# Convolution operands read from two column-shifted, gapless copies of each split grid

## The edit

The high part is made by ScalarE in place of VectorE, as two copies side by side: the 17 rows of each grid with columns 0 to 15, and with columns 1 to 16 (1088 elements a partition for two images, where it was 578). GpSimd subtracts for the left copy's low part and VectorE for the right one's (544 each). A matmul takes copy b and rows a to a+15, 256 adjacent elements of each image. A new semaphore tells that the right low part is made.

```diff
@@ -619,8 +619,8 @@
     with ExitStack() as ctx:
         m = Mem(nc, ctx)
         xin = [m.sb(f"grid_in{i}", [P, CH, GS, GS]) for i in range(RING)]
-        gh = [m.sb(f"grid_hi{i}", [P, 2, GS, GS], F32R) for i in range(RING)]
-        gl = [m.sb(f"grid_lo{i}", [P, 2, GS, GS], F32R) for i in range(RING)]
+        gh = [m.sb(f"grid_hi{i}", [P, 2, 2 * GS, NB], F32R) for i in range(RING)]
+        gl = [m.sb(f"grid_lo{i}", [P, 2, 2 * GS, NB], F32R) for i in range(RING)]
         win = [m.sb(f"window{jj}", [P, KROW]) for jj in range(PARTS)]
         bh = [m.sb(f"band_hi{jj}", [P, 4, DIM, PATCH, PATCH], F32R) for jj in range(PARTS)]
         bl = [m.sb(f"band_lo{jj}", [P, 4, DIM, PATCH, PATCH], F32R) for jj in range(PARTS)]
@@ -635,7 +635,8 @@
         ps_vk = [m.ps(f"ps_vkb{i}") for i in range(2)]
         s_in = [m.sem(f"grid_in{i}_loaded") for i in range(RING)]
         s_gh = m.sem("grid_hi_made")
-        s_gl = m.sem("grid_lo_made")
+        s_gl = m.sem("grid_lo_left_made")
+        s_gr = m.sem("grid_lo_right_made")
         s_win = [m.sem(f"window{jj}_loaded") for jj in range(PARTS)]
         s_bhi = m.sem("bands_hi_made")
         s_band = m.sem("bands_made")
@@ -658,6 +659,17 @@
                               ap=[[PADK, PATCH], [1, PATCH], [1, RWIN]])
                 eng.dma_start(win[jj][i * NPL:(i + 1) * NPL, 0:RWIN], src).then_inc(s_win[jj], 16)
 
+        def columns(s, shift):
+
+            c, half = s // 2, s % 2
+            rows = xin[c % RING][:, 2 * half:2 * half + 2].rearrange("p b y x -> p (b y) x")
+            return rows[:, :, shift:shift + NB]
+
+        def both_columns(s):
+
+            v = columns(s, 0)
+            return bass.AP(tensor=v.tensor, offset=v.offset, ap=[list(v.ap[0]), [1, 2], [GS, 2 * GS], [1, NB]])
+
         def quadrants(jj):
 
             w = win[jj][:].rearrange("p (o u w) -> p o u w", o=DIM, u=PADK)
@@ -674,6 +686,7 @@
                     jj, part = c * CH // n_batch, c % (n_batch // CH)
 
                     sp.wait_ge(s_gl, h * SLOTS + 2 * c + 2)
+                    sp.wait_ge(s_gr, h * SLOTS + 2 * c + 2)
                     row = (h + PART[jj] * HEADS) * DIM
                     src = grid_d[part * CH:(part + 1) * CH, bass.ds(row, DIM), :]
                     sp.dma_start(xin[c % RING][:].rearrange("p b y x -> p b (y x)"),
@@ -707,12 +720,8 @@
 
                     pool.wait_ge(s_gh, h * SLOTS + s + 1)
                     s = s % SLOTS
-                    c, half = s // 2, s % 2
-                    nc.gpsimd.tensor_tensor(
-                        gl[s % RING][:].rearrange("p b y x -> p (b y x)"),
-                        xin[c % RING][:, 2 * half:2 * half + 2].rearrange("p b y x -> p (b y x)"),
-                        gh[s % RING][:].rearrange("p b y x -> p (b y x)").bitcast(F32),
-                        ALU.subtract).then_inc(s_gl, 1)
+                    nc.gpsimd.tensor_tensor(gl[s % RING][:, 0], columns(s, 0), gh[s % RING][:, 0].bitcast(F32),
+                                            ALU.subtract).then_inc(s_gl, 1)
 
                 def body(h, last):
                     for s in range(SLOTS):
@@ -736,16 +745,12 @@
 
             @block.vector
             def _(dve):
-                def grid_hi(h, s):
-
-
-                    dve.wait_ge(s_conv, h * SLOTS + s + 1)
-                    wrap, s = s // SLOTS, s % SLOTS
-                    c, half = s // 2, s % 2
-                    dve.wait_ge(s_in[c % RING], (h + wrap) * (16 * CHUNKS // RING) + 16 * (c // RING + 1))
-                    nc.vector.tensor_copy(gh[s % RING][:].rearrange("p b y x -> p (b y x)"),
-                                          xin[c % RING][:, 2 * half:2 * half + 2].rearrange("p b y x -> p (b y x)")
-                                          ).then_inc(s_gh, 1)
+                def grid_lo(h, s):
+
+                    dve.wait_ge(s_gh, h * SLOTS + s + 1)
+                    s = s % SLOTS
+                    nc.vector.tensor_tensor(gl[s % RING][:, 1], columns(s, 1), gh[s % RING][:, 1].bitcast(F32),
+                                            ALU.subtract).then_inc(s_gr, 1)
 
                 def band_hi(h, jj):
 
@@ -793,7 +798,7 @@
                 def body(h, last):
                     for s in range(SLOTS):
                         if s + 2 < SLOTS or not last:
-                            grid_hi(h, s + 2)
+                            grid_lo(h, s + 2)
 
                         if s == 1:
                             dve.wait_ge(s_conv, h * SLOTS + 3)
@@ -809,12 +814,13 @@
                         if NPAIR + 3 <= s < UNITS + 3:
                             collect(h, s - NPAIR - 3)
 
+                dve.sem_inc(s_gr, 2 * RING)
                 dve.sem_inc(s_tl, 2)
                 dve.sem_inc(s_g, 2)
                 dve.sem_inc(s_ks, 3)
                 band_hi(0, 0)
-                grid_hi(0, 0)
-                grid_hi(0, 1)
+                grid_lo(0, 0)
+                grid_lo(0, 1)
                 band_hi(0, 1)
                 with dve.Fori(0, n_heads - 1) as h:
                     body(h, False)
@@ -822,6 +828,14 @@
 
             @block.scalar
             def _(act):
+                def grid_hi(h, s):
+
+                    act.wait_ge(s_conv, h * SLOTS + s + 1)
+                    wrap, s = s // SLOTS, s % SLOTS
+                    c = s // 2
+                    act.wait_ge(s_in[c % RING], (h + wrap) * (16 * CHUNKS // RING) + 16 * (c // RING + 1))
+                    nc.scalar.activation(gh[s % RING][:], both_columns(s), ACT.Copy).then_inc(s_gh, 1)
+
                 def read_conv(h, s):
                     jj, pair = s // NPAIR, s % NPAIR
                     act.wait_ge(s_conv, h * SLOTS + s + 4)
@@ -856,8 +870,10 @@
                         dst = vt[:, pair % 2, :, 1]
                     nc.scalar.activation(dst, src, ACT.Copy).then_inc(s_th, 1)
 
-                def body(h):
+                def body(h, last):
                     for s in range(SLOTS):
+                        if s + 2 < SLOTS or not last:
+                            grid_hi(h, s + 2)
                         read_conv(h, s)
                         if 2 <= s < UNITS + 2:
                             unit_hi(h, s - 2)
@@ -871,8 +887,11 @@
 
                 for jj in range(PARTS):
                     load_window(act, 0, jj)
-                with act.Fori(0, n_heads) as h:
-                    body(h)
+                grid_hi(0, 0)
+                grid_hi(0, 1)
+                with act.Fori(0, n_heads - 1) as h:
+                    body(h, False)
+                body(n_heads - 1, True)
                 for i in range(2):
                     act.wait_ge(s_qst[i], 16 * (n_heads * NPAIR // 2 + 1))
 
@@ -884,13 +903,15 @@
                         pe.wait_ge(s_band, h * PARTS + jj + 1)
 
                     pe.wait_ge(s_gl, h * SLOTS + s + 1 + 2 * RING)
+                    pe.wait_ge(s_gr, h * SLOTS + s + 1 + 2 * RING)
 
                     pe.wait_ge(s_ev, h * SLOTS + s + 1)
                     k = 0
                     for a in range(2):
                         for b in range(2):
                             ws = [v[jj][:, 2 * a + b].rearrange("p o y x -> p (o y x)") for v in (bh, bl)]
-                            xs = [v[s % RING][:, :, a:a + NB, b:b + NB] for v in (gh, gl)]
+                            xs = [v[s % RING][:, b].rearrange("p (t y) x -> p t (y x)", t=2)[:, :, a * NB:a * NB + PLANE]
+                                  for v in (gh, gl)]
                             for w, mv in split_passes(ws[0], ws[1], xs[0], xs[1]):
                                 last = nc.tensor.matmul(ps_c[s % RING][:], w, mv, start=(k == 0), stop=(k == 11))
                                 k += 1
```

## The computation

```
qkv = einsum('bchw,oc->bohw', x, w_qkv)                        # 768 channels
dw  = depthwise 5x5 convolution of qkv, padding 2
agg = einsum('bgihw,goi->bgohw', dw by groups of 8, w_pw)      # 96 groups, 8x8 each
q, k, v = parts of concat(qkv, agg), 64 heads of 3*8 channels; relu(q), relu(k); v gets a row of ones
vk  = einsum('bhen,bhdn->bhed', v, k);  out = einsum('bhed,bhdn->bhen', vk, q)
out = out[:, :, :-1] / (out[:, :, -1:] + 1e-15)
y   = einsum('bchw,oc->bohw', out, w_proj), batch norm;  result = x + y
```

## Where the time went without the edit

| | before |
|---|---|
| median of the runs | 5517.12 us |
| profiled execution, time | 5515.23 us |
| its span | 5513.5 us |
| TensorE busy | 5308.2 us (96%) |
| VectorE busy | 3090.8 us (56%) |
| ScalarE busy | 2073.4 us (38%) |
| GpSimd busy | 2236.9 us (41%) |
| granted TensorE clock, mean | 0.993 |
| from 1683 to 4300 us (nearly all of stage 2): TensorE / VectorE / ScalarE / GpSimd busy | 2597.8 / 1282.7 / 685.9 / 1138.6 us of 2617 |
| granted clock there | 1.00 |

### Its profile

How to read it: one execution, slowest core, us unless ns; L and a number is a source line. 1 busy time by engine, 2 the same in 40 slices (tenths; PEclk the granted TensorE clock), 3 DMA queues, 4 the chain that set the end, 5 groups by cost and what they waited for, 6 DMA issues and landing times. The chain is left out here.

```text
span 5513.5 us, 91121 instructions
## 1 busy us (share of the span) xinstructions
PE 5308.2 (96%) x27988; PEld 4246.5 (77%) x27988; DVE 3090.8 (56%) x5653; ACT 2073.4 (38%) x3718; POOL 2236.9 (41%) x1832
## 2 busy tenths in 40 slices
PE   7999999999998999999999999999999989999998
PEld 5887888888887787887887878878888766666666
DVE  5554544544545444454454544544445468888887
ACT  4445544544542222222222222222222235545454
POOL 2212212211312444444444444444444436666666
PEclk9999999999999999999999999999999999999999
DMA  5545555555543444434434344344443456776764
GB/s 227 224 201 218 224 213 213 216 226 213 212 201 138 132 124 120 133 116 129 128 114 134 121 127 128 115 131 126 122 129 118 123 197 256 267 273 259 276 259 191
DMA packets 390192, 975.19 MB, mean 177 GB/s; under 512 B 20288, under 2 KB 283296, under 8 KB 361376
## 3 DMA queue, kind: packets, MB, share of 16 engines
q1 hardware_dynamic: 318720, 905.93, 45.6%
q10 hardware_dynamic: 71424, 68.66, 3.9%
HBM read 542.94 MB, written 431.58 MB: 177 GB/s over the span
## 5 line engine op out<-in xcount | busy, mean ns | idle before, releaser
L711 POOL TENSOR_TENSOR grid_lo<-grid_in,grid_hi 128x578 fp32r<-128x578 f32 x768 | 1021.5, 1330 | 1496.7 <-DVE grid_hi L746 1496.7
L895 PE MATMUL ps_conv<-grid_hi,band_hi 128*128 128x512 f32 x3072 | 1294.0, 421 | 17.9 <-POOL grid_lo L711 17.9
L895 PE MATMUL ps_conv<-grid_lo,band_hi 128*128 128x512 f32 x3072 | 1259.2, 410 | 0.0
L895 PE MATMUL ps_conv<-grid_hi,band_lo 128*128 128x512 f32 x3072 | 1253.7, 408 | 0.0
L423 POOL TENSOR_TENSOR xl<-xraw,xh 128x1024 fp32r<-128x1024 f32 x120 | 346.7, 2948 | 1219.6 <-ACT xh L374 1219.6
L832 ACT ACTIVATE kv_agg<-ps_conv 128x512 f32<-128x512 f32 x512 | 306.7, 599 | 1315.5 <-PE ps_conv L895 1315.5
L895 PEld LDWEIGHTS ps_conv<-grid_lo,band_hi 128*128 128x128 f32 x3072 | 582.3, 190 | 171.5
L895 PEld LDWEIGHTS ps_conv<-grid_hi,band_hi 128*128 128x128 f32 x3072 | 583.2, 190 | 159.3 <-issue 18.0
L895 PEld LDWEIGHTS ps_conv<-grid_hi,band_lo 128*128 128x128 f32 x3072 | 585.7, 191 | 143.3
L531 PE MATMUL ps_qkv<-xh,wq_hi 128*128 128x512 f32 x1536 | 613.5, 399 | 81.8 <-ACT stage_v L389 61.7
L531 PE MATMUL ps_qkv<-xl,wq_hi 128*128 128x512 f32 x1536 | 603.6, 393 | 0.0
(11 more groups left out here) (122 smaller groups left out, 9300.0 us busy)
## 6 DMA issues: line engine op xcount, KB each, us to landing
grid_in<-grid SPq DMA_DIRECT2D x384, 578.0 KB, 4.0
q_raw<-relu_q SPq DMA_DIRECT2D x80, 1024.0 KB, 9.4
grid<-stage_q SPq DMA_DIRECT2D x32, 2312.0 KB, 6.9
grid<-stage_k SPq DMA_DIRECT2D x32, 2312.0 KB, 6.9
grid<-stage_v SPq DMA_DIRECT2D x32, 2312.0 KB, 7.0
xraw<-in_x SPq DMA_DIRECT2D x32, 2048.0 KB, 10.5
relu_q<-qbuf SPq DMA_DIRECT2D x32, 2048.0 KB, 11.1
relu_q<-q_agg ACTq DMA_DIRECT2D x256, 256.0 KB, 2.4
```

The lines of the kernel that those rows point to most:

```text
L711: nc.gpsimd.tensor_tensor(gl[s % RING][:].rearrange("p b y x -> p (b y x)"), xin[c % RING][:, 2 * half:2 * half + 2].rearrange("p b y x -> ...
L895: last = nc.tensor.matmul(ps_c[s % RING][:], w, mv, start=(k == 0), stop=(k == 11))
```

## Measured

The edit saved 1.6% of the run time.

The change takes 5431.73 us, the median of four runs (5426.38 to 5438.42), against 5518.03 us before: a ratio of 0.9844, 95% interval 0.9827 to 0.9861, or 86 us faster. The profiled execution took 5426.38 us, with a span of 5424.3 us. Its granted clock was 0.992 in the mean and 1.00 in the stage.

The account below looks back on a forecast made before the run. The prediction took TensorE's matmul pace to bound the convolution stage: 5517 us, less 172 for gapless reading, plus 12 for store waits and a longer start, gives about 5358 us, range 5335 to 5430.

Parts of the forecast that it names:

- The bound: Convolution stage: TensorE is the limit, its matmuls back to back, with only 17.9 us idle ahead of the first one.
- The cause of the gain: Convolution matmuls: reading 16-element runs out of rows of 17 makes them start 246 ns apart, against 227 in the final projection.
- The size of that term: Convolution matmuls: if the gaps cost the 19 ns each, 9216 matmuls give back about 172 us.
- What the makers cost: Beside TensorE's path: ScalarE's copy at most 1.27 us, VectorE's subtraction about 0.74 us, GpSimd's 1.33 us shrinking slightly.
- the charge of 12 us for stalls and a longer start: Convolution stage: 12 us added for ScalarE's store waits in q slots, with copies queued behind, and for a longer start.
- 3.8 us of work with the 5.4 us of two slots: Convolution slots: bank read, a unit's high part, copy and low part take some 3.8 us in sequence; at least 5.4 available.
- The strongest other side: Convolution stage: gaps not the cause, 246 ns stay, copies stall TensorE 0.3 us in 256 q slots, about 5594 us; slower 0.07.

## Afterwards

### Why the prediction was right in its mechanism and wrong in its size

The prediction was 5358 us, between 5335 and 5430; the change took 5431.73 us. The direction and the bound were right, and the gain was 86 us where 159 were forecast. (The terms of the forecast, 5517 - 172 + 12, add up to 5357.)

**The bound: right.** The prediction took TensorE to be the limit of the convolution stage. Before the change it was busy in all of 2400 us in the middle of that stage, after it in 2381.72 of them, and its matmul pace carried over to the time.

**The cause of the gain: right, and now shown.** The prediction took the pace of the convolution matmuls to come from reading 16-element runs out of rows of 17. They started 246 ns apart before and 232 ns after. With the old pattern put back into the matmul and all else of the change left in place the pace was 245 ns and the kernel took 5525.17 us (ratio to before 1.0011); with the old makers of the grids and only the operand read as two runs of 256, it was 235 ns and 5416.63 us (0.9816). So the main cause of the measured outcome is that the matmuls read two runs of 256 elements in place of 32 runs of 16 out of rows of 17: 3.77 us a head in a stage that TensorE bounds, 121 us over 32 heads.

**The size of that term: the step that failed.** The gain of pace was taken as 19 ns for each of 9216 matmuls, 172 us, because the projection stage runs at 227 ns. It measured 13 ns in the mean of all of them (14 in the q slots), 121 us. The projection's matmul had the same shape and type and one run of 512, but its operands also lie elsewhere in the partition. With the change reading one run of 512 in place of two of 256 the pace stayed at 234 ns. With the starts of the change's two runs at multiples of 64 bytes in place of 32 bytes past them it was 230.6 ns. Only with one run of 512, every operand at the same place within 2048 bytes as in the other stages, and the same 512 elements read in every quadrant, did the q slots reach 227 ns, and even then the shortest head took 80.34 us, 4.9 less than before, which over 32 heads is 156 us and not 172. A pace measured in another stage carries with it how that stage's operands lie and are read.

The Trainium skill, in SBUF — State Buffer, section "Door 1: The DMA port swizzle", speaks of lines of 16 bytes and a penalty for each access that crosses to a new one. By that, rows of 17 floats cost more since a run of 16 that starts off a line touches five instead of four. The runs agree in part: 245 ns with such starts, 239 with runs of 16 that all start on 64 bytes. They differ where no more lines are touched: 32 runs with gaps between them, all starting on 64 bytes, still cost 9 ns more than two runs from such starts, and 32 bytes are two whole lines, yet moving the starts by them gave 2 ns. There the measurement decides.

**What the makers cost: most durations right, the consequence undersized.** The second step that failed is the charge of 12 us for stalls and a longer start. ScalarE's copy was put at no more than 1.27 us and took 1.11; VectorE's subtraction at 0.74 and took 0.77. GpSimd was to shrink slightly from 1.33 us and grew to 1.59: it took 1.79 us where VectorE's subtraction of the other copy overlapped it for over 0.6 us, and 1.26 us elsewhere. Stalls and the later start came to 32 us: the head boundaries took 24.8 us more than before (26.4 against 1.6), and the first convolution matmul came 7.3 us later (1734.29 against 1726.95), 3.3 us of it in its wait for the first low part (21.2 against 17.9 us). The rest of those 7.3 us passed in the stage before, which the change does not touch; that part is not explained, and the end of that stage lay anywhere from 1709.1 to 1713.6 us in the ten traces.

The sum closes: 121 - 25 - 7 = 89 us, and the profiled spans differ by 89.2 us.

**Where the stall came from.** The prediction named it: copies behind the waits for the q stores. It compared 3.8 us of work with the 5.4 us of two slots and left the wait for a store out of that sum, though one such wait lasts up to 4.2 us. ScalarE may wait for a store before each read of a q bank, and the copies that TensorE needs next stand behind that read in the same queue. Before, VectorE made the high part, and such waits (138.8 us in the middle 2400 us of the stage) cost nothing. With the old makers and the long runs they were 209.8 us, nearly the change's 222.6, and TensorE still did not wait. With four q buffers in place of two and no other edit to the change all those waits are gone, every head after the first takes 81.45 us and the kernel 5403.33 us, 28 us less. The stall also needs the faster pace: with the old pattern put back (245 ns) ScalarE had the same load and TensorE did not wait in those 2400 us; with 32 gapped runs on 64-byte starts (239 ns) the head boundaries lost 23 us; with all operands placed and read as in the other stages (227 ns) they lost 64 us, all of the further gain of pace went with them, and the kernel took 5437.29 us. Pace is not all: with 64-byte starts, two runs of 256 (231 ns) lost 32 us and one run of 512 (232 ns) 42 us, and the change itself 26 at 232 ns. How the transfers fall may count too; that was not settled.

**The strongest other side** that the prediction named was that the gaps do not matter and the stalls cost 0.3 us a q slot, 77 us. The first half was wrong, and the head boundaries lost a third of that.

**Open.** Which property of the placement gives the last 4 ns, the distance between moving operand and weights or the starts within 2048 bytes, was not separated: the run that reached 227 ns changed both, and it also read one run, with the same elements in all quadrants. Nor was it separated whether the gaps or the number of runs slow the matmul: every pattern with gaps had 32 runs. One run of 512 from a 64-byte start was no faster (232 ns) than two of 256 from such starts (230.6), which no theory here explains. The two kernels whose matmuls read one run of 512, the one with 32 gapped runs on 64-byte starts, and the one with all operands placed alike were run once each; their paces are clear, but their times are no finer than the 12 us over which the runs of the change spread.

### What to carry to other kernels

On a stage that TensorE bounds, compare the distance between the starts of its matmuls with that of the same shape elsewhere in the kernel; here 246 ns stood against 227, and the operand's access pattern accounted for 13 of the 19 ns, 121 us. In this kernel long runs and starts on 64 bytes were the faster choice; size the gain from a run with the operands where they will lie. When work moves to an engine because it has idle time, look at what that engine waits for in order: waits for stores that cost nothing before delayed TensorE once it depended on the instructions behind them, and two more buffers took those stalls away.

### What the runs showed of the hardware that was not expected

- The pace of a 128x128 by 512 fp32r matmul at full granted clock went from 227 to 246 ns with the place and the pattern of its operands: 227 in one run placed as in the other stages, with the same elements each time; 231 in two runs and 232 in one from 64-byte starts; 232 to 234 in one or two runs from starts 32 bytes off; 235 in two runs from any multiple of 4 bytes; 239 in 32 runs on 64-byte starts; 245 to 246 in 32 runs from rows of 17.
- The work of VectorE, ScalarE and GpSimd did not move it: 232.8 ns with all three idle, 232.7 ns over all intervals.
- GpSimd's subtraction of 544 elements took 1.59 us in the mean: 1.79 us in the 480 cases in which VectorE's subtraction of the other copy overlapped it for over 0.6 us, 1.26 us in the other 288, 255 of which it also overlapped, but for less.
